# Raw rows turned, centred query weights and a late deviation in cross and masked attention

## The chip, the cores and the metric

The kernel runs on one core of one Trainium2 chip. The metric is the device time of one execution in microseconds, here the median of several runs. The engines are named as in the profile: PE is TensorE (PEld its weight loads), DVE is VectorE, ACT is ScalarE, POOL is GpSimd, SP issues most of the transfers.

## The reference

The program is four layers on x of 32 sequences, 128 rows and 128 columns each, with a context of 96 columns. Each layer is an attention and a feed-forward part; ahead of both stands a layer norm without gain.

```python
def _layernorm(x, axis=-1, eps=1e-05):
    m = jnp.mean(x, axis=axis, keepdims=True)
    v = jnp.var(x, axis=axis, keepdims=True)
    return (x - m) / jnp.sqrt(v + eps)
...
x = x + _L0_xattn_ref(_layernorm(x, axis=-1), ctx_768, L0_xattn_wq, L0_xattn_bq, ...)   # cross, 16 heads of 8, with biases
x = x + _L0_ffn_ref(...)                                                                # routed experts
x = x + _L1_xattn_ref(...)
x = x + _L1_ffn_ref(...)
x = x + _L2_xattn_ref(_layernorm(x, axis=-1), ctx_768, mask_BxS_bk0, L2_xattn_Wq, L2_xattn_Wkv)   # masked, 16 heads of 8
x = x + _L2_ffn_ref(...)
x = x + _L3_xattn_ref(...)
x = x + _L3_ffn_ref(...)
```

What matters here are the queries of layers 0 and 2: the normed rows times the query weights, plus a bias in layer 0, times the row's mask in layer 2. Keys and values come from the context alone.

## The kernel before

Everything stays on the chip in float32: X holds all sequences with their rows on the 128 partitions. The stages follow one another, and inside a stage the work of one sequence, an item, is spread over several ticks of a software pipeline. `attention16` writes cross attention (stage `a0`), masked attention (`a2`) and a causal self-attention (`b2`), which the change leaves as it is. Each engine's program is written out by hand as a list of steps per tick; `item(lag)` is the sequence that a step with that lag works on, so in tick t the step `item(F)` handles sequence t - 1, and `item(L)` sequence t - 2. An engine runs its list strictly in this order, and each step begins with waits on semaphores that other engines raise. `ahead` of the first item the context's first four sequences are loaded; SP loads each further one when a projection has freed its buffer.

One item goes this way. VectorE takes the statistics of its rows (`stats`, `bn_stats` at L267; `aggregate`, L274). GpSimd makes the reciprocal deviation with a power (`rsqrt`, L278 and L280). VectorE subtracts the mean and multiplies by the deviation (`norm`, L287). TensorE turns the rows (`pe_hT`, L404) into PSUM bank FR, ScalarE copies them to `hT` (`a_hT`, L953), and TensorE makes queries, keys and values into the same bank (`pe_qkv`, L415 and L416). VectorE takes them out (`v_qkv`): in cross attention queries and keys with their biases in one instruction (L603), in masked attention the queries times the mask (L606) and the keys by a copy (L608), and then the values (L616 or L619). TensorE turns queries and keys (`pe_turn`, L424), VectorE spreads the keys (`v_kx`, L719), ScalarE copies the queries (`a_qT`, L929). VectorE cuts queries and keys into a high part (`high`, L715) and GpSimd into a low part (`g_low`, L838), which TensorE stacks (`pe_stack_k` and `pe_stack_q`, L430) once the row maxima are there (`v_max`, L727, two halves), and ScalarE casts the stacked queries (`a_qS`, four instructions L943). Scores, exponentials (L966), values (L494), the division (`normed` on GpSimd, L747), the turn back (`v_heads_back`, L755), the output projection (L519 or L521) and the residual (`v_residual`, L761) follow in later ticks. GpSimd adds the output bias to X ahead of the residual (`g_bias`, L871).

VectorE's list in a tick of cross and masked attention is: `v_kx`, `stats`, `high`, `v_heads_back`, `norm`, the route's rows, `v_max` half 0, `aggregate`, `v_heads`, the route, `v_qkv`, `v_residual`, `v_max` half 1. ScalarE's is `a_qT`, `a_qS`, `a_hT`, the route (L2514 among it), `a_kS`, two exponentials. GpSimd's is `rsqrt`, `g_bias`, `g_low`, `normed`, the route.

Cross attention has the route of the following experts hooked into its ticks: VectorE normalises finished rows again (L2256 to L2275), sums the choices and places, and GpSimd scatters the rows by indirect transfers (L2471). The line numbers are those of the kernel before.

Of the kernel before, what the change touches and what calls it, by code (L numbers as in the profile page):

```python
# [23 lines left out]
RING = 4  # L24
# [48 lines left out]
def build(nc, a, out):  # L73
    ctx = ExitStack()
    with ctx:
# [177 lines left out]

        def stat_stages(at):

# [3 lines left out]
            rows_in = X[:].rearrange("t g s d -> t (g s) d")  # L259

            def stats(v, it, hooked=False):
                if due(it.n - RING + 1):
                    v.wait_ge(s_h, at(s_h, it.n - RING + 1))
                if isinstance(it.n, int) and it.n == X_BEGIN * RING:
                    v.wait_ge(x_rest, 16)
                row = rows_in[:, it.n, :] if hooked else X[:, it.g, it.s, :]
                v.bn_stats(bn[:, it.s, :], row).then_inc(s_bn, 1)  # L267
# [40 lines left out]
        def attention16(p, before, kind, post=None):  # L308
# [28 lines left out]
            s_out, s_xb, s_done = sem("out"), sem("xb"), sem("done")  # L337
            stats, aggregate, rsqrt, norm, s_h = stat_stages(at)
            s_added = sem("yd") if causal else s_done
# [57 lines left out]
            def pe_hT(e, it):  # L397
                issued["hT"] += 1
                e.wait_ge(s_h, at(s_h, it.n + 1))
                before_it = it.n - (L - F) + 1  # L400
                if due(before_it):
                    e.wait_ge(s_kx, at(s_kx, before_it))
                    e.wait_ge(s_qT, at(s_qT, before_it))
                e.transpose(FR[:, 0:T], h[:, it.s, :], ident[:, :]).then_inc(s_hps, 1)  # L404

            def pe_qkv(e, it):
# [4 lines left out]
                if causal:  # L411
                    m = e.matmul(FR[:, 0:192], hT[:, it.s, :], w[p + "wqkv"][:, :], start=True, stop=True)
                else:
                    e.wait_ge(s_ctx[it.s], at(s_ctx[it.s], 16 * (it.g + 1)))
                    e.matmul(FR[:, 0:D], hT[:, it.s, :], w[p + "wq"][:, :], start=True, stop=True)  # L415
                    m = e.matmul(FR[:, D:3 * D], ctxT[:, it.s, :], w[p + "wkv"][:, :], start=True, stop=True)  # L416
# [107 lines left out]
            def tensor(e):  # L524
# [6 lines left out]
                if causal:  # L531
                    for item in unrolled(last):
# [28 lines left out]
                        if it := item(O):  # L561
                            pe_out(e, it)
                else:
                    for item in unrolled(last):
                        if it := item(L):
# [28 lines left out]
            def v_qkv(e, it):  # L594
# [4 lines left out]
                e.wait_ge(s_qkv, at(s_qkv, it.n + 1))  # L599
                src = FR[:, 0:2 * D]  # L600
                dst = qk[:, it.s % 2].rearrange("p a h d -> p (a h d)")
                if has_bias:
                    e.tensor_tensor(dst, src, w[p + "bqk"][:, :], ALU.add).then_inc(s_qkf, 1)  # L603
                if masked:

                    e.tensor_scalar(qk[:, it.s % 2, 0].rearrange("p h d -> p (h d)"), FR[:, 0:D],  # L606
                                    keep[:, it.g, it.s:it.s + 1], None, ALU.mult)
                    e.tensor_copy(qk[:, it.s % 2, 1].rearrange("p h d -> p (h d)"), FR[:, D:2 * D])\  # L608
                     .then_inc(s_qkf, 1)
# [147 lines left out]
            def v_residual(e, it):  # L757
# [3 lines left out]
                e.tensor_tensor(X[:, it.g, it.s, :], X[:, it.g, it.s, :], TP[1][:, 0:D], ALU.add).then_inc(s_done, 1)  # L761

            def v_post_rows(e, item):
                if (it := item(O + post["STATS"])) and not causal:
# [3 lines left out]
            def vector(e):  # L768
# [36 lines left out]
                else:  # L805
                    for item in unrolled(last):
                        if it := item(L):
                            v_kx(e, it)
                        if it := item(0):
                            stats(e, it)  # L810
                        if it := item(F + 1):
                            high(e, it)
                        if it := item(O):
                            v_heads_back(e, it)
                        if it := item(1):
                            norm(e, it, h[:, it.s, :])
                        if post:
# [51 lines left out]
            def g_bias(e, it):  # L869
                e.wait_ge(s_h, at(s_h, it.n + 1))  # L870
                e.tensor_tensor(X[:, it.g, it.s, :], X[:, it.g, it.s, :], w[p + "bo"][:, :], ALU.add)\  # L871
                 .then_inc(s_xb, 1)

            def pool(e):
# [16 lines left out]
                if causal:  # L891
# [15 lines left out]
                    return  # L907
                for item in unrolled(last if post else L + 3):
                    if it := item(0):
                        rsqrt(e, it)  # L910
                    if projected and (it := item(1)):
                        g_bias(e, it)
                    if it := item(F + 1):
                        g_low(e, it)
                    if it := item(L + 3):
# [54 lines left out]
            def scalar(e):  # L970
# [26 lines left out]
                else:  # L997
                    for item in unrolled(last if post else L + 3):
# [14 lines left out]
                        if causal and post and (it := item(O + post["STATS"])):  # L1013
                            e.wait_ge(s_added, at(s_added, it.n + 1))
                            post["a_squares"](e, it)
            totals(stats=B, rstd=B, h=B, bn=B, ve=B, hps=B, hT=B, qkv=B, qkf=B * (2 if causal else 1), v=B,
                   hi=B, lo=2 * B, turn=B, kx=B, qT=B, tk=B, kS=B, tq=B, qS=B, s=2 * B, mx=2 * B,
                   st=2 * B, exp=2 * B, av=B, rec=B, values_turned=B, values_normed=2 * B, o=B, out=B, done=B,
                   pad=n_pad)
            if projected and not causal:  # L1020
                totals(xb=B)
            if causal:
                totals(h2=B, ms=4 * B, rope=3 * B, turns=1, fr_read=B, sum=B, rs3=B, gate=B, eg=B, gt=B, yb=B,
                       yd=B, wo_half=1)
# [1811 lines left out]
```

## Time and profile before

| | us |
|---|---|
| median of 3 runs | 1818.85 (1816.59 to 1822.35) |
| the profiled execution | 1818.89 |
| its span on the core | 1817.1 |
| PE busy | 1485.4 (82%) |
| DVE busy | 1285.4 (71%) |
| ACT busy | 975.9 (54%) |
| POOL busy | 856.1 (47%) |

The busy shares are means over stages that are built differently. A stage of attention is read in its timeline: every instruction with its start, its duration and, in brackets, how long its engine sat idle before it and for whom it waited. Instructions of one line that follow each other closely are one row with a count.

### The profile page before, as it was taken

How to read it: one execution, taken by the hardware profiler on the slowest of the kernel's cores; microseconds unless marked ns; L12 is line 12 of the kernel's file. 1: busy time of each engine (PE TensorE's matmuls, PEld its weight loads, DVE VectorE, ACT ScalarE, POOL GpSimd, SP SyncE). 2: the span in 40 equal slices, each digit the busy share in tenths (PEclk: the TensorE clock that was granted, in tenths of full speed). 3: DMA queues.
4: the chain of work that ended last, by engine and by line, in shares of the span. 5: the costliest groups of instructions: out<-in, count | busy, mean ns of one | idle time of the engine just before them, and what ended most of it. 6: DMA issues, size and time to landing. Idle time of an engine off the chain costs nothing. (4 is left out here: it accounts for less than half of the span.)

```text
span 1817.1 us, 37545 instructions
## 1 busy us (share of the span) xinstructions
PE 1485.4 (82%) x11614; PEld 1154.2 (64%) x11614; DVE 1285.4 (71%) x4062; ACT 975.9 (54%) x2017; POOL 856.1 (47%) x1432
## 2 busy tenths in 40 slices
PE   5999967967898999788885999889676999999740
PEld 3666637956687778455552556556476899889630
DVE  4899952257777777688874788888455678888622
ACT  2788834546343343477772788888443444444310
POOL 2446653365110010233225788998544555665426
PEclk9999967989899999699995899999789899999965
DMA  6776116611000000000000000000065000000043
GB/s 209 242 259 230 63 32 212 213 50 39 5 1 1 1 1 1 8 9 8 9 4 1 1 2 1 6 9 9 23 209 173 14 14 14 21 21 17 30 138 90
DMA packets 60975, 108.56 MB, mean 60 GB/s; under 512 B 11715, under 2 KB 49748, under 8 KB 59988
## 3 DMA queue, kind: packets, MB, share of 16 engines
q1 hardware_dynamic: 54644, 93.67, 16.3%
q0 software_dynamic: 6144, 12.60, 2.3%
q8 instruction: 92, 1.51, 0.3%
q14 instruction: 95, 0.78, 0.1%
HBM read 89.72 MB, written 52.17 MB: 78 GB/s over the span
## 5 line engine op out<-in xcount | busy, mean ns | idle before, releaser
L727 DVE TENSOR_REDUCE parts<-PS 128x8 fp32r<-128x1024 f32 x192 | 234.2, 1220 | 51.9 <-PE PS L463 47.7
L966 ACT ACTIVATE P<-PS 128x1024 f32<-128x1024 f32 x192 | 198.3, 1033 | 71.6 <-PE PS L478 71.6
L943 ACT CAST qS<-PS 32x512 fp32r<-32x512 f32 x384 | 220.9, 575 | 8.6 <-PE PS L430 5.3
L1817 DVE SCALAR_TENSOR_TENSOR X<-PS,wt,X 128x128 f32 (+1 forms) x480 | 134.6, 344 | 45.4 <-PE PS L1660 39.0
L1949 ACT ACTIVATE P<-PS,w_f_b 128x512 f32<-128x512 f32 x128 | 88.0, 687 | 141.8 <-PE PS L1641 139.9
L278 POOL TENSOR_TENSOR ve<-mv,eps_t 128x1 f32<-128x1 f32 x160 | 31.9, 200 | 265.4 <-DVE mv L274 265.0
L1660 PEld LDWEIGHTS PS<-w_f_w,P 128*128 128x128 f32 x1024 | 129.3, 192 | 39.8 <-issue 28.0
L1660 PE MATMUL PS<-w_f_w,P 128*128 128x128 f32 x1024 | 141.4, 282 | 13.8 <-DVE X L1817 12.0
L478 PE MATMUL PS<-qS,kS 128*128 128x512 f32 x384 | 149.5, 445 | 1.1 <-ACT P L966 1.0
L430 PE MATMUL PS<-ident_r,parts 128*128 128x128 f32 x768 | 127.3, 295 | 26.1 <-issue 19.3
L430 PEld LDWEIGHTS PS<-ident_r,parts 128*128 128x128 f32 x768 | 106.7, 202 | 50.2 <-issue 35.5
L494 PE MATMUL PS<-P,vx 128*32 128x128 f32 x3072 | 128.0, 287 | 4.4 <-ACT P L966 4.4
L857 POOL TENSOR_TENSOR rrs<-rsq,neg_half 128x20 f32<-128x20 f32 x32 | 113.3, 3539 | 24.3 <-DVE rsq L660 24.3
L463 PE MATMUL PS<-kx,qT 32*128 32x512 f32 x384 | 101.4, 524 | 2.2 <-ACT qT L929 2.2
L494 PEld LDWEIGHTS PS<-P,vx 128*32 128x32 f32 x3072 | 75.0, 112 | 38.7 <-issue 26.5
L280 POOL TENSOR_TENSOR rstd<-ve,neg_half 128x1 f32<-128x1 f32 x160 | 89.3, 558 | 12.5
L838 POOL TENSOR_TENSOR parts<-qk,parts 128x128 fp32r<-128x128 f32 x192 | 85.0, 463 | 7.3 <-DVE parts L715 6.3
L1872 POOL TENSOR_TENSOR ve<-mv,eps_t 128x4 f32<-128x4 f32 x8 | 1.6, 200 | 179.1 <-DVE mv L1728 179.1
L478 PEld LDWEIGHTS PS<-qS,kS 128*128 128x128 f32 x384 | 66.1, 199 | 21.6 <-ACT P L966 16.6
L935 ACT CAST kS<-PS 128x512 fp32r<-128x512 f32 x96 | 56.8, 592 | 37.2 <-PE PS L430 37.2
L2588 POOL DMA_INDIRECT G<-hs,idx x64 | 63.3, 990 | 22.9 <-issue 15.4
L2471 POOL DMA_INDIRECT hs<-hD,idx x64 | 67.2, 1050 | 13.6 <-issue 11.9
(301 smaller groups left out, 4273.6 us busy)
## 6 DMA issues: line engine op xcount, KB each, us to landing
P<-in_f_blob SPq DMA_DIRECT2D x12, 578.0 KB, 4.6
Y<-in_f_blob SPq DMA_DIRECT2D x11, 578.0 KB, 4.9
ctxT<-in_ctxT SPq DMA_DIRECT2D x128, 48.0 KB, 1.7
tok<-hs SPq DMA_DIRECT2D x46, 128.0 KB, 3.0
hs<-yo SPq DMA_DIRECT2D x46, 128.0 KB, 3.7
P<-in_f_blob SPq DMA_DIRECT2D x12, 450.0 KB, 4.1
Y<-in_f_blob SPq DMA_DIRECT2D x11, 450.0 KB, 4.3
w_f_w<-in_f_w SPq DMA_DIRECT2D x2, 1024.0 KB, 5.6
```

Source lines behind the costliest of these rows:

```text
L280: q.tensor_tensor(rstd[:, it.s, :], ve[:, it.s, :], neg_half[:, 0:1], ALU.pow).then_inc(s_rs, 1)
L430: m = e.matmul(TP[which][:, g * T:(g + 1) * T], parts[:, it.s, which, 4 * g:4 * g + 4, :, :].rearrange("p h c d -> p (h c d)"), ident_r[:, ...
L463: m = e.matmul(S_ps[:, i, :], qT[r:r + 32, it.s, :], kx[r:r + 32, it.s % 2, :, :].rearrange("p j t -> p (j t)"), start=not causal, stop=True)
L478: m = e.matmul(ST_ps[:, i, :], kS[:, it.s % 2, g, :], qS[:, it.s % 2, g, :, :].rearrange("p j t -> p (j t)"), start=not causal, stop=True)
L494: m = e.matmul(OB[32 * g:32 * g + 32, pair * T:(pair + 1) * T], vx[:, it.s, 128 * j + 32 * g:128 * j + 32 * g + 32], P[:, it.s % 2, 4 * g ...
L727: e.tensor_reduce(parts[:, it.s, 0, 8 * half:8 * half + 8, 3, 0], S_ps[:, :, :].rearrange("p i (j t) -> p (i j) t", t=T), AXX, ALU.max)\
L857: e.tensor_tensor(rrs[:, :], rsq[:, :], neg_half[:, 0:n_heads], ALU.pow).then_inc(s_rs3, 1)
L943: m = e.copy(qS[r, it.s % 2, :, j, :], TP[0][r, :].rearrange("p (g t) -> p g t", g=4))
L966: e.activation(P[:, it.s % 2, 8 * half:8 * half + 8, :].rearrange("p h t -> p (h t)"), ST_ps[:, :, :].rearrange("p j n -> p (j n)"), ACT.E ...
L1660: m = e.matmul(YP[(n_steps * b + x) % 2][:, s * T:(s + 1) * T], lhs, w2[:, x, t * D:(t + 1) * D], start=(t == 0), stop=(t == tiles - 1))
L1817: m = e.scalar_tensor_tensor(out=X_s, in0=rows, scalar=wt[:, b, s, x:x + 1], in1=X_s, op0=ALU.mult, op1=ALU.add)
L1949: e.activation(gt[:, (x % 2) * tiles + t, :], ZP[i % 4][:, :], ACT.Gelu if kind == "gelu" else ACT.Relu, bias=b1[:, x, t:t + 1]).then_inc( ...
```

## The change

In cross and masked attention the rows are no longer normed ahead of the projection. `pe_hT` turns the raw rows of X. So that the mean falls out, the query weights are centred once per stage: `pe_column_sums` multiplies a matrix of ones by the weights into bank OB, and `v_centre` subtracts a 128th of it from the weights on VectorE; the first projection waits for that. The deviation is multiplied in when `v_qkv` takes the queries out of PSUM: in cross attention one instruction does deviation and bias for the queries and a second adds the bias of the keys, in masked attention the instruction for the queries multiplies by the deviation and the mask. `v_qkv` now waits for the deviation (`rstd`). The step `norm` leaves VectorE's list, and the ring of the statistics is freed by `v_qkv` instead. `g_bias`, which writes to X, waits for the turn and the statistics. GpSimd's list becomes `g_low`, `g_bias`, `rsqrt`, `normed`, the route.

```diff
+            stats, aggregate, rsqrt, norm, s_h = stat_stages(at, None if causal else s_qkf)
...
-                e.wait_ge(s_h, at(s_h, it.n + 1))
+                if causal:
+                    e.wait_ge(s_h, at(s_h, it.n + 1))
+                elif kind == "cross" and isinstance(it.n, int) and it.n == X_BEGIN * RING:
+                    e.wait_ge(x_rest, 16)
                 before_it = it.n - (L - F) + 1
                 if due(before_it):
                     e.wait_ge(s_kx, at(s_kx, before_it))
                     e.wait_ge(s_qT, at(s_qT, before_it))
-                e.transpose(FR[:, 0:T], h[:, it.s, :], ident[:, :]).then_inc(s_hps, 1)
+                rows = h[:, it.s, :] if causal else X[:, it.g, it.s, :]
+                e.transpose(FR[:, 0:T], rows, ident[:, :]).then_inc(s_hps, 1)
+
+            def pe_column_sums(e):
+                e.matmul(OB[:, 0:D], ones[:, :], w[p + "wq"][:, :], start=True, stop=True).then_inc(s_centred, 1)
...
+                    if isinstance(it.n, int) and it.n == 0:
+                        e.wait_ge(s_centred, at(s_centred, 2))
...
+                    pe_column_sums(e)
...
                 e.wait_ge(s_qkv, at(s_qkv, it.n + 1))
-                src = FR[:, 0:2 * D]
-                dst = qk[:, it.s % 2].rearrange("p a h d -> p (a h d)")
+                e.wait_ge(s_rs, at(s_rs, it.n + 1))
+                q, k = (qk[:, it.s % 2, which].rearrange("p h d -> p (h d)") for which in range(2))
                 if has_bias:
-                    e.tensor_tensor(dst, src, w[p + "bqk"][:, :], ALU.add).then_inc(s_qkf, 1)
+                    e.scalar_tensor_tensor(out=q, in0=FR[:, 0:D], scalar=rstd[:, it.s, :], in1=w[p + "bqk"][:, 0:D],
+                                           op0=ALU.mult, op1=ALU.add)
+                    e.tensor_tensor(k, FR[:, D:2 * D], w[p + "bqk"][:, D:2 * D], ALU.add).then_inc(s_qkf, 1)
                 if masked:
 
-                    e.tensor_scalar(qk[:, it.s % 2, 0].rearrange("p h d -> p (h d)"), FR[:, 0:D],
-                                    keep[:, it.g, it.s:it.s + 1], None, ALU.mult)
-                    e.tensor_copy(qk[:, it.s % 2, 1].rearrange("p h d -> p (h d)"), FR[:, D:2 * D])\
+                    e.tensor_scalar(q, FR[:, 0:D], rstd[:, it.s, :], keep[:, it.g, it.s:it.s + 1],
+                                    ALU.mult, ALU.mult)
+                    e.tensor_copy(k, FR[:, D:2 * D])\
                      .then_inc(s_qkf, 1)
...
+            def v_centre(e):
+
+                e.wait_ge(s_centred, at(s_centred, 1))
+                e.scalar_tensor_tensor(out=w[p + "wq"][:, :], in0=OB[:, 0:D], scalar=-1.0 / D, in1=w[p + "wq"][:, :],
+                                       op0=ALU.mult, op1=ALU.add).then_inc(s_centred, 1)
...
                             stats(e, it)
+                            if isinstance(it.n, int) and it.n == 0:
+                                v_centre(e)
                         if it := item(F + 1):
                             high(e, it)
                         if it := item(O):
                             v_heads_back(e, it)
-                        if it := item(1):
-                            norm(e, it, h[:, it.s, :])
...
             def g_bias(e, it):
-                e.wait_ge(s_h, at(s_h, it.n + 1))
+                e.wait_ge(s_hps, at(s_hps, it.n + 1))
+                e.wait_ge(s_bn, at(s_bn, it.n + 1))
                 e.tensor_tensor(X[:, it.g, it.s, :], X[:, it.g, it.s, :], w[p + "bo"][:, :], ALU.add)\
                  .then_inc(s_xb, 1)
...
                 for item in unrolled(last if post else L + 3):
+                    if it := item(F + 1):
+                        g_low(e, it)
+                    if projected and (it := item(1)):
+                        g_bias(e, it)
                     if it := item(0):
                         rsqrt(e, it)
-                    if projected and (it := item(1)):
-                        g_bias(e, it)
-                    if it := item(F + 1):
-                        g_low(e, it)
                     if it := item(L + 3):
                         normed(e, it)
```

## Rows read from the trace of the kernel before

**Rows 1.** Timeline, masked attention, 842 to 850 us (start, us, engine, line, operation, [idle before])
```profile
842.89 0.35 DVE L606 TENSOR_SCALAR qk<-PS,keep 128x128 f32<-128x128 f32 x1 [0.63 <-POOL parts L838]
...
843.74 1.22 DVE L727 TENSOR_REDUCE parts<-PS 128x8 fp32r<-128x1024 f32 x1
...
844.88 0.68 DVE L719 TENSOR_TENSOR kx<-PS,jmask 128x512 fp32r<-128x512 f32 x1
...
845.79 2.34 ACT L943 CAST qS<-PS 32x512 fp32r<-32x512 f32 x4
...
846.72 0.14 PEld L404 LDWEIGHTS PS<-ident,h 128*128 128x128 f32 x1 [0.34 <-DVE h L287]
...
848.15 0.27 ACT L953 COPY hT<-PS 128x128 f32<-128x128 f32 x1
...
848.80 0.60 PE L416 MATMUL PS<-w_a_wkv,ctxT 128*128 128x256 f32 x2
...
849.53 0.35 DVE L606 TENSOR_SCALAR qk<-PS,keep 128x128 f32<-128x128 f32 x1 [0.44 <-PE PS L416]
```

**Rows 2.** Timeline, cross attention with the route, 121.5 to 129.5 us
```profile
122.06 0.42 DVE L603 TENSOR_TENSOR qk<-PS,w_a_bqk 128x256 f32<-128x256 f32 x1 [0.30 <-PE PS L416]
...
122.79 1.22 DVE L727 TENSOR_REDUCE parts<-PS 128x8 fp32r<-128x1024 f32 x1
...
125.41 0.30 DVE L287 TENSOR_SCALAR h<-X,mv,rstd 128x128 f32<-128x128 f32 x1
...
125.63 0.28 DVE L2256 BATCH_NORM_STATS2 bnD<-X 128x6 f32<-128x128 f32 x1
...
127.20 0.27 ACT L953 COPY hT<-PS 128x128 f32<-128x128 f32 x1
127.37 0.27 ACT L2514 COPY hT<-PS 128x128 f32<-128x128 f32 x1
...
128.01 0.60 PE L416 MATMUL PS<-w_a_wkv,ctxT 128*128 128x256 f32 x2
...
128.75 0.42 DVE L603 TENSOR_TENSOR qk<-PS,w_a_bqk 128x256 f32<-128x256 f32 x1
```

**Rows 3.** Timeline, cross attention ahead of the route, 41 to 66 us
```profile
55.50 0.43 DVE L603 TENSOR_TENSOR qk<-PS,w_a_bqk 128x256 f32<-128x256 f32 x1 [0.62 <-PE PS L416]
...
62.02 0.42 DVE L603 TENSOR_TENSOR qk<-PS,w_a_bqk 128x256 f32<-128x256 f32 x1 [0.62 <-PE PS L416]
```

**Rows 4.** Timeline, the starts of cross and of masked attention
```profile
13.10 0.29 DVE L267 BATCH_NORM_STATS2 bn<-X 128x6 f32<-128x128 f32 x1
...
15.23 0.45 PE L404 MATMUL PS<-ident,h 128*128 128x128 f32 x1 [15.23 <-DVE h L287]
...
730.69 0.29 DVE L267 BATCH_NORM_STATS2 bn<-X 128x6 f32<-128x128 f32 x1 [1.36 <-issue]
...
732.78 0.45 PE L404 MATMUL PS<-ident,h 128*128 128x128 f32 x1 [4.37 <-DVE h L287]
...
733.66 0.80 PE L415 MATMUL PS<-w_a_wq,hT 128*128 128x128 f32 x2 [0.43 <-ACT hT L953]
...
734.25 1.06 PE L416 MATMUL PS<-w_a_wkv,ctxT 128*128 128x256 f32 x2
...
735.35 0.35 DVE L606 TENSOR_SCALAR qk<-PS,keep 128x128 f32<-128x128 f32 x1 [2.62 <-PE PS L416]
```

**Rows 5.** Page's groups (busy, mean ns), then single lines (ns min/median/max)
```profile
L1817 DVE SCALAR_TENSOR_TENSOR X<-PS,wt,X 128x128 f32 (+1 forms) x480 | 134.6, 344 | 45.4 <-PE PS L1660 39.0
...
L2272 DVE TENSOR_SCALAR hD<-Y,rsD x32: 271/275/506, 1058.2 to 1306.3; 128x128 f32<-128x128 f32 x32
...
L2275 DVE TENSOR_SCALAR hD<-X,mvD,rsD x64: 324/333/1987, 65.8 to 1720.8; 128x128 f32<-128x128 f32 x64
```

**Rows 6.** Timeline, end of masked attention, 935 to 941 us
```profile
939.17 0.86 POOL L838 TENSOR_TENSOR parts<-qk,parts 128x128 fp32r<-128x128 f32 x2 [2.38 <-DVE parts L715]
939.24 0.47 DVE L287 TENSOR_SCALAR h<-X,mv,rstd 128x128 f32<-128x128 f32 x1
```

## What the change was forecast to do

> **What bounds the kernel now.** I read the page's costliest groups first, for prices, and then the timeline, once at the start of each of the two stages that the change touches (cross attention from 13 us, masked attention from 731 us) and once in a stretch of each in which one item is finished per tick. In such a stretch the reader should look for the closed loop: which instruction's end starts which, until the same instruction comes round again.
>
> In masked attention it closes as follows [rows 1]. VectorE's first instruction of `v_qkv` (L606) starts at 842.89; behind it in VectorE's order stand the two copies, the residual, and the second row maximum L727, which runs from 843.74 to 844.96. Behind that is `kx` (L719, to 845.56), which releases ScalarE's `qT`, and the same maximum releases the second stack on TensorE. Right after that ScalarE makes its four casts into `qS` (L943, 845.79 to 848.13), and only behind them, in ScalarE's own order, the copy `hT` (L953, 848.15). The copy releases the query projection L415, the key and value projection follows (L416, to 849.40), and its end starts the next L606 at 849.53. The round takes 6.64 us and no step in it waits for the normalised rows: the turn of `h` (L404) was issued at 846.72, and its result lies there until ScalarE has finished the casts at 848.13. VectorE idles for 0.44 us ahead of it, until L416 has ended.
>
> Cross attention has the same loop [rows 2], with two differences that its rows price. It makes queries and keys in one instruction (L603) instead of two: from L603 at 122.06 to the maximum at 122.79 are 0.73 us, where masked attention takes 843.74 - 842.89 = 0.85 us. And ScalarE makes the route's copy (L2514) behind `hT`, 0.17 us behind the start of L953 (127.20 and 127.37). Before the route runs, its period is 62.02 - 55.50 = 6.52 us [rows 3]; with 0.12 for the second instruction that gives masked attention's 6.64, and with 0.17 for the copy it gives 6.69, the period from 122.06 to 128.75 [rows 2]. Three periods out of one loop is my main evidence that this loop, and neither VectorE's nor GpSimd's sum, sets both stages.
>
> **The change, part by part.** Working against the profiled execution's 1818.89 us, of which 1817.1 are the span; the median of the runs shown is 1818.85, the same for this purpose. I call 0.3% (5.5 us) about what a measurement of this kernel can tell from no change.
>
> Normalisation off VectorE: 32 instructions of 0.30 us [rows 2] in each stage go. In both stages they lie between `heads_back` and the first maximum, beside ScalarE's casts, off the loop. Gain in steady state: nothing. The cover is ScalarE's 2.34 us of casts [rows 1]; without it the turn's wait for `h`, 0.34 us [rows 1], would be the gain.
>
> Turning raw rows: the turn can be issued up to 0.34 us earlier and waits just as long for ScalarE. Nothing in steady state.
>
> Query's instruction in cross attention: L603 becomes a scalar_tensor_tensor on 128 columns and a tensor_tensor on 128. The nearest scalar_tensor_tensor from PSUM takes 344 ns [rows 5], L606 takes 0.35 [rows 1], so the pair should take what masked attention's pair takes: +0.12 us on the loop per tick (0.85 - 0.73). VectorE's order puts this ahead of the residual and the maximum, so it is not covered. Below it could only be nothing if VectorE were late anyway, which is a rival below.
>
> Query's instruction in masked attention: one more scalar read per partition. A tensor_scalar with one such scalar has a median of 275 ns (L2272), one with two 333 ns (L2275) [rows 5]: +0.06 us, between 0 and that.
>
> The wait on `rstd` in `v_qkv`: the value is ready a tick earlier, so nobody is late; but the wait is one more, the fourth, on VectorE's queue, directly behind the one that the projection releases. With a single wait the instruction starts 0.04 us after L416's end (734.25 + 1.06 = 735.31, start 735.35) [rows 4]; with three, 0.13 us (849.40 to 849.53) [rows 1]. Two further waits cost 0.09; one further lies between 0 and 0.10, and I take 0.07, because it stands behind the projection's wait and not ahead of it. Everything behind `v_qkv` in VectorE's order is late by that: residual, maximum, `kx`.
>
> GpSimd's order: `g_low` now starts behind `high` instead of behind `rstd` and the bias, earlier in the tick, and with it the values `normed`. The stacks that read the low parts are issued behind the turn and wait for the maximum as well, so nothing on the loop moves; in ticks of the route where GpSimd was late a few hundredths come back, which I leave out. The bias now waits for the turn, issued earlier in the tick; no more than order.
>
> Centring, once per stage: a 128x128 matmul and a scalar_tensor_tensor. In return the first item needs no statistics before its turn. In masked attention VectorE starts at 730.69, when the pads are ready [rows 4]; TensorE can start then with the column sums and turn one matmul later, 0.4 us by the stage's first matmuls (two of L415 in 0.80), at 731.1, against 732.78 before: -1.7 us. The weights are centred by some 731.6 (0.5 for the matmul, 0.1 for the wait, 0.35 for an instruction like L606), no later than the copied turn (731.1 + 0.9, since L415 comes 0.88 behind the turn now), so that is hidden. In cross attention the turn goes from 15.23 to 13.10 + 0.4 = 13.5: -1.7 us. If the centring were the later of the two, half of that would be lost.
>
> Sum: cross attention 31 periods x (0.12 + 0.07) = +5.9; masked attention 31 x (0.06 + 0.07) = +4.0; starts -3.4. Together **+6.5 us, 1825.4 us**. With every unknown at its low end (no price for the wait and the scalar): 31 x 0.12 - 3.4 = +0.3, 1819.2. At the high end (0.10 and 0.06, half the gain at the starts): 31 x 0.22 + 31 x 0.16 - 1.7 = +10.1, 1829.0.
>
> **The port that VectorE shares with GpSimd.** One turn of masked attention shows VectorE's normalisation at 0.47 us instead of 0.30 while GpSimd made a low part (L287 at 939.24, two of L838 in 0.86 us from 939.17) [rows 6]. Up to now `g_low` mostly runs beside `v_qkv` and the second maximum, which read PSUM. After the change it runs behind `high`, in cross attention beside the route's own normalisation (L2275) and its small sums over SBUF. Each could lose up to 0.2 us in a tick with the route. VectorE's spare time in such a tick is between none (128.75, no idle) and 0.30 (122.06) [rows 2], plus what the removed normalisation frees (0.22, the step from L287 at 125.41 to the next instruction at 125.63).
> The Trainium skill ("SBUF — State Buffer", section "SBUF: two separate sides") says that VectorE and GpSimd hold one pair of ports exclusively, for a whole instruction, so that the later one blocks when VectorE uses both ports or has two SBUF inputs. By that rule the trace agrees (0.47 against 0.30), and the move of `g_low` would speak against this change. The sum above does without it.
>
> **The rivals.**
> 1. *Shared port*: in half of cross attention's 31 periods VectorE is late by 0.2 us more and becomes the bound there: +6.5 + 3.1 = +9.6, 1828.5. It decides from the point where the losses exceed the spare time, 0.22 to 0.5 us. For it: the 0.47. Against: that spare time.
> 2. *No more than the split*: the fourth wait is taken while the projection still runs, and the second scalar costs nothing: +0.3, 1819.2. The change then does away with work that cost nothing, and neither gains nor loses.
> 3. *VectorE's sum is the bound* (the other side): row 128.75 shows no idle ahead of L603. If VectorE's work set both periods, a tick would lose 0.22 and gain 0.12 in cross attention, 0.06 in masked: 31 x -0.10 + 31 x -0.16 - 3.4 = -11.5, 1807.4; in cross attention alone, with masked attention's +4.0, it is -2.5, 1816.4. It decides where VectorE comes to `v_qkv` later than 0.14 us after L416's end. Against: 128.01 + 0.60 = 128.61 to 128.75 is 0.14, as behind the idle ticks; the 0.44 us of idle in masked attention; and the three periods that add up.
> 4. *The turn is on the loop*: if ScalarE's copy `hT` were released by the turn and not by the casts, up to 0.34 us of each period would come off: 62 x -0.34 + 9.9 - 3.4 = -14.6, 1804. Against: the copy starts 0.02 us behind the last cast.
>
> **How the numbers follow.** The forecast has a chance of 0.53, rival 1 0.10, rival 2 0.20, rival 3 0.12 (a third of it in cross attention alone), rival 4 0.05. The predicted time is the forecast's, 1825.4; its own range is 1819.2 to 1829.0. For 8 in 10 I go down to 1814, which leaves out rivals 3 and 4 but for 1816.4, 0.13, and up to 1831, above which I put 0.04. Slower by over 0.3% begins at 1824.3: four fifths of the forecast (0.42) and rival 1, together 0.52. Within 0.3%: rival 2, the rest of the forecast and rival 3 in cross attention alone, 0.35. Faster by over 0.3%: what is left of rivals 3 and 4, 0.13.
>
> **What would show it.** In the profile of the changed kernel: masked attention's period 6.77 and cross attention's 6.88 with the route, measured from one `v_qkv` to the next; `hT` still starting right behind the fourth cast; masked attention's first projection L415 1.7 us earlier after the stage's start; 0.2 us from the projection's end to `v_qkv`. I am wrong if the periods stay at 6.64 and 6.69 or fall, if `hT` no longer follows the casts, or if VectorE is found without idle time ahead of `v_qkv` in most ticks of cross attention.

## The result, and the profile after

The changed kernel takes 1824.62 us (median of 10 runs, 1820.14 to 1830.31), the kernel before 1818.55 (10 runs, 1814.26 to 1822.35): a ratio of 1.0033, 95% interval 1.0022 to 1.0043, so 4.0 to 7.8 us slower. The prediction was 1825.4.

The timeline of masked attention after, over one turn of the loop (start, us, engine, line, operation, idle before):

```profile
846.09 0.41 DVE L621 TENSOR_SCALAR qk<-PS,rstd,keep 128x128 f32<-128x128 f32 x1 [0.80 <-PE PS L428]
...
847.00 1.22 DVE L742 TENSOR_REDUCE parts<-PS 128x8 fp32r<-128x1024 f32 x1
...
849.05 2.34 ACT L965 CAST qS<-PS 32x512 fp32r<-32x512 f32 x4
...
849.89 0.33 PE L411 MATMUL PS<-ident,X 128*128 128x128 f32 x1
...
851.41 0.27 ACT L975 COPY hT<-PS 128x128 f32<-128x128 f32 x1
...
852.06 0.60 PE L428 MATMUL PS<-w_a_wkv,ctxT 128*128 128x256 f32 x2
...
852.86 0.41 DVE L621 TENSOR_SCALAR qk<-PS,rstd,keep 128x128 f32<-128x128 f32 x1 [0.80 <-PE PS L428]
```

It is the loop of [rows 1], a little longer in two places. From `v_qkv` to the maximum are 847.00 - 846.09 = 0.91 us, 0.85 before. From the projection's end (852.06 + 0.60 = 852.66) to the next `v_qkv` are 0.20 us, 0.13 before. The rest stands: the raw rows' turn (L411) lies finished at 850.22, and the copy `hT` starts at 851.41, right behind the fourth cast. VectorE idles 0.80 us where it idled 0.44 to 0.63: the removed normalization has become idle time.

Cross attention with the route, the same view:

```profile
122.73 0.35 DVE L616 SCALAR_TENSOR_TENSOR qk<-PS,rstd,w_a_bqk 128x128 f32<-128x128 f32 x1 [0.38 <-PE PS L428]
123.00 0.28 DVE L618 TENSOR_TENSOR qk<-PS,w_a_bqk 128x128 f32<-128x128 f32 x1
...
123.59 1.22 DVE L742 TENSOR_REDUCE parts<-PS 128x8 fp32r<-128x1024 f32 x1
...
126.15 0.88 POOL L859 TENSOR_TENSOR parts<-qk,parts 128x128 fp32r<-128x128 f32 x2 [2.44 <-DVE parts L730]
...
126.72 0.36 DVE L2362 TENSOR_TENSOR tmp<-located,selc 128x32 f32<-128x32 f32 x1
...
128.82 0.60 PE L428 MATMUL PS<-w_a_wkv,ctxT 128*128 128x256 f32 x2
...
129.62 0.35 DVE L616 SCALAR_TENSOR_TENSOR qk<-PS,rstd,w_a_bqk 128x128 f32<-128x128 f32 x1 [0.17 <-PE PS L428]
```

The two instructions and what follows take 123.59 - 122.73 = 0.86 us to the maximum, where [rows 2] shows 0.73, and the gap behind the projection is again 0.20. The period is 129.62 - 122.73 = 6.89 us, 6.69 before. VectorE still idles 0.17 and 0.38 us ahead of `v_qkv`.

The two starts:

```profile
13.36 0.77 PE L414 MATMUL PS<-w_a_wq,ones 128*128 128x128 f32 x2 [13.36 <-DVE region L2744]
...
13.91 0.42 PE L411 MATMUL PS<-ident,X 128*128 128x128 f32 x1
...
14.16 0.29 DVE L781 SCALAR_TENSOR_TENSOR w_a_wq<-PS,w_a_wq 128x128 f32<-128x128 f32 x1 [0.59 <-PE PS L414]
...
14.44 1.28 ACT L975 ACT_TABLE_LOAD   x1 [14.44 <-PE PS L411]
...
15.73 0.27 ACT L975 COPY hT<-PS 128x128 f32<-128x128 f32 x1
...
17.74 0.35 DVE L616 SCALAR_TENSOR_TENSOR qk<-PS,rstd,w_a_bqk 128x128 f32<-128x128 f32 x1 [2.81 <-PE PS L428]
...
735.83 0.29 DVE L269 BATCH_NORM_STATS2 bn<-X 128x6 f32<-128x128 f32 x1 [1.36 <-issue]
...
737.11 0.80 PE L427 MATMUL PS<-w_a_wq,hT 128*128 128x128 f32 x2 [0.43 <-ACT hT L975]
...
737.70 1.06 PE L428 MATMUL PS<-w_a_wkv,ctxT 128*128 128x256 f32 x2
...
738.80 0.41 DVE L621 TENSOR_SCALAR qk<-PS,rstd,keep 128x128 f32<-128x128 f32 x1 [1.52 <-PE PS L428]
```

In masked attention the first projection comes 737.11 - 735.83 = 1.28 us behind the stage's start, against 2.97 in [rows 4]: -1.7. In cross attention the first `v_qkv` comes at 17.74; it came at 19.08: -1.3. The centring (14.16 to 14.45) ends ahead of the copy.

The profiled execution of after is one of its longer ones, 1828.73, 9.8 us over that of before. Some 4 of them, beyond the longer periods, lie where masked attention fills, and TensorE's granted clock stayed at its lower level for longer there. The stage starts at 730.69 before and at 735.83 after. Stretches of 10 us (busy time of PE, PEld, DVE, ACT and POOL, then the granted clock: 0.50 is 1.2 GHz, 1.00 is 2.4), before:

```profile
755.00:765.00 10.00, 9.46 (x69) 6.03 (x68) 7.25 (x16) 6.79 (x12) 2.83 (x8) 0.82 0.04 12
```

and after:

```profile
755.00:765.00 10.00, 9.26 (x44) 6.07 (x43) 5.24 (x11) 6.58 (x12) 2.48 (x6) 0.50 0.03 7
765.00:775.00 10.00, 10.00 (x57) 6.15 (x57) 5.53 (x12) 5.77 (x11) 2.16 (x6) 0.50 0.02 5
775.00:785.00 10.00, 9.02 (x84) 5.66 (x82) 7.58 (x17) 7.35 (x14) 3.41 (x10) 0.90 0.02 7
```

Before has left the lower level within the stretch from 755, some 25 to 35 us into the stage; after leaves it in the stretch from 775, some 40 to 50 us in. The change is not shown to cause that: over the 14 profiled kernels of this study, with and without the change, the fourth interval between two `v_qkv` of this fill is anywhere from 6.1 to 9.8 us (before 6.88, after 9.48; the kernel before with one added wait 9.49, the kernel after with GpSimd's old order 7.60). So the steady periods below carry the argument, and the time is judged by the medians.

### The profile page after: what moved, and what is told of

Read it like the earlier page. It is cut to its first block and busy times, and to the rows that moved or that the text cites. A ratio compares the mean times of both kernels' runs of the same rounds, so it can differ in the third digit from the quotient of the medians.

```text
span 1826.9 us, 37555 instructions
## 1 busy us (share of the span) xinstructions
PE 1488.0 (81%) x11618; PEld 1156.3 (63%) x11618; DVE 1276.6 (70%) x4032; ACT 975.7 (53%) x2017; POOL 858.5 (47%) x1432
```

## The experiments

Each kernel was timed 5 to 13 times beside the kernel before. Periods are means from one `v_qkv` to the next, cross attention from the ninth to the last item (with the route), masked attention from the ninth to the 28th; the gap is the median from the projection's end to `v_qkv` in masked attention.

| kernel | median us | ratio to before (95%) | cross | masked | gap |
|---|---|---|---|---|---|
| before | 1815.9 to 1818.6 in the sets | | 6.70 | 6.65 | 0.14 |
| after | 1824.62 | 1.0033 (1.0022 to 1.0043) | 6.88 | 6.78 | 0.21 |
| e1, wait ahead of the maximum | 1820.88 | 1.0019 (1.0006 to 1.0033) | 6.82 | 6.71 | 0.14 |
| e2, GpSimd's old order | 1822.84 | 1.0032 (1.0015 to 1.0049) | 6.89 | 6.78 | 0.21 |
| e3, before, GpSimd's new order | 1820.84 | 1.0021 (1.0007 to 1.0035) | 6.78 | 6.65 | 0.14 |
| e4, before, split alone | 1822.35 | 1.0028 (1.0015 to 1.0041) | 6.82 | 6.71 | 0.14 |
| e8, waits swapped | 1818.57 | 1.0015 (1.0002 to 1.0028) | 6.81 | 6.71 | 0.14 |
| e11, before, wait alone | 1822.44 | 1.0019 (1.0006 to 1.0032) | 6.77 | 6.72 | 0.21 |
| e5, before, copy behind two casts | 1812.78 | 0.9985 (0.9971 to 0.9998) | 6.95 | 6.38 | 0.14 |
| e6, after, copy behind two casts | 1807.69 | 0.9955 (0.9937 to 0.9974) | 6.95 | 6.38 | 0.21 |
| e7, e6 and e1 | 1810.80 | 0.9965 (0.9949 to 0.9980) | 7.06 | 6.38 | 0.14 |
| e9, e8, copy behind three casts | 1801.32 | 0.9911 (0.9891 to 0.9930) | 6.61 | 6.23 | 0.14 |
| e10, before, copy behind three casts | 1798.51 | 0.9900 (0.9877 to 0.9922) | 6.61 | 6.21 | 0.14 |
| e12, e9 with GpSimd's old order | 1793.54 | 0.9864 (0.9840 to 0.9887) | 6.57 | 6.23 | 0.14 |

**The split alone (e4)**, in the kernel before:

```diff
-                    e.tensor_tensor(dst, src, w[p + "bqk"][:, :], ALU.add).then_inc(s_qkf, 1)
+                    e.scalar_tensor_tensor(out=dst[:, 0:D], in0=FR[:, 0:D], scalar=ones[:, 0:1],
+                                           in1=w[p + "bqk"][:, 0:D], op0=ALU.mult, op1=ALU.add)
+                    e.tensor_tensor(dst[:, D:2 * D], FR[:, D:2 * D], w[p + "bqk"][:, D:2 * D],
+                                    ALU.add).then_inc(s_qkf, 1)
...
-                                    keep[:, it.g, it.s:it.s + 1], None, ALU.mult)
+                                    ones[:, 0:1], keep[:, it.g, it.s:it.s + 1], ALU.mult, ALU.mult)
```

> The kernel before, with only the form of the new instructions behind the projection: in the cross attention the one sum over query and key becomes a product with a column of ones and a sum on the query half and a sum on the key half; in the masked attention the query's product takes a second scalar column, of ones. What is computed stays the same, no wait is added, and the normalization ahead of the turn stays. The theory (the split costs 0.12 us a turn of the loop in the cross attention, the second scalar 0.06 us in the masked one, and the added wait the rest): periods 6.69 + 0.12 = 6.81 and 6.645 + 0.06 = 6.705, the time 31 x (0.12 + 0.06) = 5.6 us over the kernel before. Rival (the added wait alone makes the loss, and the instructions' length is hidden): periods 6.69 and 6.645, no change of time.

The periods are 6.82 and 6.71: +0.12 and +0.06, as expected. Masked attention's query instruction (timeline):

```profile
843.35 0.60 PE L416 MATMUL PS<-w_a_wkv,ctxT 128*128 128x256 f32 x2
...
844.09 0.41 DVE L609 TENSOR_SCALAR qk<-PS,ones,keep 128x128 f32<-128x128 f32 x1 [0.62 <-POOL parts L841]
```

It takes 0.41 us where L606 takes 0.35 [rows 1], and the gap stays at 0.14. The time, 2.7 to 7.5 us over before, holds the expected 5.6. This kernel still has the normalization.

**The wait alone (e11)**, one line in the kernel before:

```diff
                 e.wait_ge(s_qkv, at(s_qkv, it.n + 1))
+                e.wait_ge(s_rs, at(s_rs, it.n + 1))
```

> The kernel before with one line added: a wait of VectorE for the deviation, always already fulfilled, directly behind its wait for the projection. Nothing else. The theory (a wait dispatched after the last arrival costs 0.07 us a turn): gap 0.14 to 0.21 us, periods 6.69 to 6.76 and 6.645 to 6.715, time 62 x 0.07 = 4.3 us above the kernel before, which with the 5.6 us of the split and some 3 us less at the starts is the whole change. Rival: gap and periods as before.

```profile
841.84 0.60 PE L416 MATMUL PS<-w_a_wkv,ctxT 128*128 128x256 f32 x2
...
842.64 0.35 DVE L607 TENSOR_SCALAR qk<-PS,keep 128x128 f32<-128x128 f32 x1 [0.69 <-POOL parts L839]
```

The instruction is as short as before, and the gap is 842.64 - 842.44 = 0.20 us. Both periods grow by 0.07, and the time, 1.1 to 5.8 us over before, holds the 4.3 expected. Here and in e4 the trace names GpSimd's low parts as releaser, for which one of the waits ahead stands; that the gap to the projection's end is the same turn after turn says that the projection came last.

**The wait ahead of the maximum (e1), and the two waits swapped (e8)**, in the kernel after; e1:

```diff
                 e.wait_ge(s_qkv, at(s_qkv, it.n + 1))
-                e.wait_ge(s_rs, at(s_rs, it.n + 1))
...
+                        if it := item(F):
+                            e.wait_ge(s_rs, at(s_rs, it.n + 1))
                         if it := item(L):
                             v_max(e, it, 0)
```

> The kernel after, with one edit: VectorE's wait for the deviation stands ahead of the first maximum of the same turn, and no longer between the projection's arrival and the first instruction that reads it. The theory (a fourth wait in the gap behind the projection costs 0.07 us on the loop that sets the period): the gap from the end of the second projection to VectorE's first instruction goes back from 0.21 to 0.14 us, the periods from 6.88 and 6.78 to about 6.81 and 6.71, and the time by 62 x 0.07 = 4 us, to about 1820. But the wait then stands ahead of the maximum, which is on the same loop: if a wait costs its time wherever it stands on the loop, the gap ahead of the maximum grows by the same 0.07 and the periods stay at 6.88 and 6.78, the time within 1 us of the kernel after. Rival (the wait is free and the longer gap comes from elsewhere): the gap behind the projection stays at 0.21 us and the time does not change.

e8:

```diff
-                e.wait_ge(s_qkv, at(s_qkv, it.n + 1))
                 e.wait_ge(s_rs, at(s_rs, it.n + 1))
+                e.wait_ge(s_qkv, at(s_qkv, it.n + 1))
```

> The kernel after, with two lines swapped: the wait for the deviation stands directly ahead of the wait for the projection instead of directly behind it. The number of waits ahead of the first instruction stays four. The theory that only a wait behind the last arrival costs (it is dispatched after that arrival; one ahead of it is dispatched while the engine waits anyway): gap 0.14 us, periods 6.81 and 6.71, time 4 us below the kernel after, as in the run with the wait moved ahead of the maximum. Rival as the prediction had it (a fourth wait costs its time by being one more): gap 0.21 us, periods 6.88 and 6.78, no change of time.

Timeline of e8:

```profile
843.34 1.23 DVE L742 TENSOR_REDUCE parts<-PS 128x8 fp32r<-128x1024 f32 x1 [0.38 <-PE PS L475]
...
845.32 0.60 PE L428 MATMUL PS<-w_a_wkv,ctxT 128*128 128x256 f32 x2
...
846.06 0.41 DVE L621 TENSOR_SCALAR qk<-PS,rstd,keep 128x128 f32<-128x128 f32 x1 [0.72 <-PE PS L428]
```

With all four waits there the gap is 846.06 - 845.92 = 0.14 us. So it is not the number of waits that costs, but what stands behind the one that is fulfilled last: 0.07 us. Ahead of the maximum (e1) the wait is free as well; there VectorE idles anyway, 0.38 us for the scores in the first row. By the medians, two lines in another order give back over half of the change's loss, +2.6 us instead of +6.1; the two intervals overlap at the edge.

The place in the list is not the whole rule. Some waits show in the trace as instructions of their own. L612 and L613 are the two swapped lines (count, ns min/median/max, first and last start); in after L612 is the projection's wait and L613 the deviation's:

```profile
L612 DVEq EVENT_SEMAPHORE  x60: 21/21/21, 31.1 to 954.4; - x60
L613 DVEq EVENT_SEMAPHORE  x64: 21/50/50, 15.6 to 954.4; - x64
```

and in e8 the other way round:

```profile
L612 DVEq EVENT_SEMAPHORE  x60: 21/21/21, 27.4 to 945.7; - x60
L613 DVEq EVENT_SEMAPHORE  x64: 21/50/50, 17.5 to 946.6; - x64
```

`v_qkv` runs 64 times, 32 in each stage. In 60 of these turns four waits are written, the low parts' first, and both kernels have the same two wait instructions. In after both start right ahead of the last `v_qkv` (954.4, the instruction 954.5); in e8 the deviation's (945.7) is over while VectorE still waits for the projection (946.6). In the first two turns of each stage only the two swapped waits are written, and only the second of them has an instruction; the first has none, so VectorE's compute instruction must carry it itself. There the order pays the other way: in after, with the projection's wait first, the gap of masked attention's first turn is 738.80 - 738.76 = 0.04 us (rows of the starts above), and in e8, with it last, 735.30 - 735.19 = 0.11 us:

```profile
734.30 0.89 PE L428 MATMUL PS<-w_a_wkv,ctxT 128*128 128x256 f32 x2
...
735.30 0.41 DVE L621 TENSOR_SCALAR qk<-PS,rstd,keep 128x128 f32<-128x128 f32 x1 [1.05 <-PE PS L428]
```

So what costs is each wait instruction that VectorE still has to pass once the last arrival is there: the gap is 0.04 us with none, 0.11 to 0.14 with one, 0.21 with two. All four waits with the projection's written first were not run; an estimate from 0.04 and 0.14 is up to 0.10 us a turn less.

e8 and e4 also answer another question. They differ in the normalization, which e4 still makes, in the waits, in the rows that are turned, and in GpSimd's order, which moves no period where the normalization is gone (e2 below). Query instructions, gap and periods are the same (6.81 and 6.71 against 6.82 and 6.71). So taking 0.30 us of work a turn off VectorE moved the periods by nothing.

**GpSimd's order (e2 in the kernel after, e3 in the kernel before).** e2, and e3 the other way round:

```diff
-                    if it := item(F + 1):
-                        g_low(e, it)
-                    if projected and (it := item(1)):
-                        g_bias(e, it)
                     if it := item(0):
                         rsqrt(e, it)
+                    if projected and (it := item(1)):
+                        g_bias(e, it)
+                    if it := item(F + 1):
+                        g_low(e, it)
```

> The kernel after, with GpSimd's calls back in the order of before: deviation, output bias, low parts. The theory (GpSimd's order lies beside the loop through both projections): periods 6.88 and 6.78 to within 0.02, the time within 2 us of the kernel after. Rival of the prediction (VectorE and GpSimd hold each other up, and the low parts now lie beside VectorE's work on the loop): the periods come back by 0.05 to 0.15 in the cross attention, the time falls by 2 to 6 us.

> The kernel before, with only GpSimd's calls in the new order: low parts, output bias, deviation. The theory: nothing on the loop reads what GpSimd writes within its slack, periods 6.69 and 6.645 as before, the time within 2 us of the kernel before. Rival: the deviation now comes behind the low parts and VectorE's normalization, which reads it, stands later in VectorE's row and holds the maximum behind it: periods longer by up to 0.1, the time 3 to 6 us longer.

In the kernel after the order does nothing to the periods. In the kernel before it costs 0.08 us a period in cross attention, 23 x 0.08 = 1.8 us of the 1.3 to 6.4 measured, so e3's theory missed. The rival named the wrong reason, a late deviation: VectorE does not idle ahead of the normalization (last column below). The groups of VectorE from 120 to 220 us (busy us, mean ns) show it, in the kernel before:

```profile
L287 DVE TENSOR_SCALAR h<-X,mv,rstd 128x128 f32<-128x128 f32 x15 | 4.5, 303 | 0.0
...
L2338 DVE TENSOR_TENSOR tmp<-located,selc 128x32 f32<-128x32 f32 x4 | 0.6, 156 | 0.0
```

and in e3:

```profile
L287 DVE TENSOR_SCALAR h<-X,mv,rstd 128x128 f32<-128x128 f32 x15 | 7.4, 491 | 0.0
...
L2338 DVE TENSOR_TENSOR tmp<-located,selc 128x32 f32<-128x32 f32 x4 | 1.4, 355 | 0.0
```

With the low parts beside it, each normalization takes 0.19 us longer. That is the hold of [rows 6], now in every turn. The Trainium skill's rule ("SBUF — State Buffer", section "SBUF: two separate sides") says that VectorE and GpSimd hold the ports they share one at a time; the trace agrees (491 ns beside the low parts, 303 without). The change removes the very instruction on which most of this hold would fall, and what remains, the 0.36 us of `tmp` in one turn of four, lay in idle time.

**The copy of the turned rows behind two casts (e5 before, e6 after, e7 with e1).** The edit, the same in all three; `a_qS` now takes which of its four casts to make:

```diff
                         if it := item(L + 1):
-                            a_qS(e, it)
+                            a_qS(e, it, range(0, 2))
                         if it := item(F):
                             a_hT(e, it)
                         if post:
                             post["a_route"](e, item, O)
                         if it := item(L + 1):
+                            a_qS(e, it, range(2, 4))
+                        if it := item(L + 1):
                             a_kS(e, it)
```

> The kernel before, with ScalarE's copy of the turned rows (and the route's beside it) put between the second and the third of the four query casts, instead of behind the fourth. The theory (the loop that sets the period runs first maximum, keys, four casts, copy of the turned rows, projections, VectorE's sums, first maximum): the copy, and the projections behind it, come 2 x 0.58 = 1.17 us sooner, until VectorE's own row is next: in the masked attention its 0.63 us of idle time ahead of the sums, less the 0.27 us by which the copy makes the casts end later, leave 0.36 us a turn, so a period of about 6.28 and 11 us in all; in the cross attention with the route VectorE idles 0.0 to 0.3 us there, and between no gain and 0.2 us a turn is expected. Time 1800 to 1808. Rival (VectorE's sum of work, or the turn itself, sets the period): no period changes by more than 0.05, the time stays within 3 us of the kernel before.

> The kernel after, with the same cut: ScalarE's copy of the turned rows (and the route's) between the second and the third query cast. The theory: VectorE no longer has the normalization, so it idles longer ahead of the sums (0.80 us in the masked attention, 0.16 to 0.40 in the cross attention with the route); less the 0.27 us of later casts that leaves 0.5 us a turn in the masked attention (period about 6.25) and 0 to 0.3 in the cross attention: 16 to 25 us below the kernel after, 1800 to 1808, and no longer above the same cut made in the kernel before by the 6 us that separate the two kernels now. That would be where the removed normalization is paid out: only when the loop through both projections is no longer the bound. Rival (the added work and wait behind the projection cost their time in any order): 6 us above the cut in the kernel before.

> The kernel after with the cut, and VectorE's wait for the deviation ahead of the first maximum instead of behind the projection's arrival. If the loop through the projections still sets the period, another 0.07 us a turn, 4 us in all, below the cut alone; if VectorE's own row sets it now, the wait costs its dispatch wherever it stands, and nothing changes.

Masked attention's period falls to 6.38 in all three, with and without the normalization, the split and the wait: 0.27 and 0.40 us below before and after, but not to 6.28 or 6.25. The loop was the right one, but a third limit came first. ScalarE and the turn in e6:

```profile
842.14 1.16 ACT L966 CAST qS<-PS 32x512 fp32r<-32x512 f32 x2
...
843.10 0.33 PE L411 MATMUL PS<-ident,X 128*128 128x128 f32 x1
...
843.52 0.27 ACT L977 COPY hT<-PS 128x128 f32<-128x128 f32 x1 [0.22 <-PE PS L411]
843.81 1.17 ACT L966 CAST qS<-PS 32x512 fp32r<-32x512 f32 x2
```

ScalarE now idles 0.22 us ahead of `hT` for the turn, which TensorE issues too late for it, and so its two last casts come late too. In cross attention, where VectorE has little idle time to give, the period even grows, to 6.95 in e5 and e6; what makes it grow is not shown. So e5's time missed the 1800 to 1808 expected, and e6's lies at its edge. That they do not differ there, nor in masked attention, says that e6's lead over e5 (their intervals overlap at the edge) is not paid by the removed normalization in the steady ticks; the starts are 3 us of it. The wait's place is worth nothing any more (e7): the loop behind it is not the limit. Its mean of 7.06 in cross attention holds one single interval of 10.14 us; the others are those of e6.

**Behind three casts (e9 after with e8's swap, e10 before).** The edit is that of e6 with `range(0, 3)` and `range(3, 4)`.

> The kernel after with the two waits swapped, and ScalarE's copy of the turned rows (and the route's) put between the third and the fourth query cast, one place later than in the cut before. In that cut ScalarE stood 0.22 us ahead of the copy in the masked attention, for TensorE's turn, which had become the last to arrive. Behind the third cast the turn is there already, and the projections still come 0.58 us sooner. The theory (the loop through both projections sets the period until ScalarE's own row does): masked period 6.71 - 0.58 = 6.13 by the projections' loop, 6.38 - 0.22 = 6.16 by ScalarE's row, so about 6.16 to 6.2, 16 us in all below the swap alone; cross attention with the route, where VectorE's idle time of about 0.2 to 0.4 is the limit, 6.6 to 6.7, 2 to 6 us. Time 1796 to 1802. Rival (some third row sets 6.38 in the masked attention): 6.38 stays and the time is that of the earlier cut, about 1808.

> The kernel before with the same later cut alone (copy between third and fourth query cast). The theory: masked period about 6.2 here as well, since ScalarE's row and not VectorE's is then the limit (VectorE's idle time of 0.63 us less 0.27 would allow 6.28); cross attention with the route, where VectorE still carries the normalization of 0.3 us, little gained: 6.6 to 6.75. Time 1801 to 1807, 3 to 7 us above the same cut in the kernel with the change. Rival (the removed normalization is worth nothing even then): within 1.5 us of that kernel.

ScalarE in masked attention of e9:

```profile
845.11 1.02 ACT L990 ACTIVATE P<-PS 128x1024 f32<-128x1024 f32 x1 [0.88 <-PE PS L490]
...
846.28 1.75 ACT L966 CAST qS<-PS 32x512 fp32r<-32x512 f32 x3
...
848.04 0.27 ACT L977 COPY hT<-PS 128x128 f32<-128x128 f32 x1
...
848.33 0.58 ACT L966 CAST qS<-PS 32x512 fp32r<-32x512 f32 x1
...
851.33 1.03 ACT L990 ACTIVATE P<-PS 128x1024 f32<-128x1024 f32 x1 [0.88 <-PE PS L490]
```

The turn is there in time, ScalarE's row has no idle time but the 0.88 us between the exponentials, and its round, 851.33 - 845.11 = 6.22 us, is the period. Both kernels are about 17 to 20 us faster than before. But e10 does not lie 3 to 7 us above e9: its median is 2.8 us below, under the 1801 to 1807 expected, and the two intervals overlap. My theory that the removed normalization is paid out once the loop is shorter fell: in cross attention both periods are 6.61. VectorE's row from 120 to 220 us, busy 96.7 us in e9 and 97.8 in e10, is nearly full in both: what e9 saves with the normalization it pays in part for the split and for `tmp`, at 0.36 us.

**The same with GpSimd's old order (e12)**, the edit of e2 made in e9:

> The kernel of the swapped waits and the later cut, with GpSimd's calls back in the order of before. With the later cut VectorE is busy 96.7 of 100 us in the cross attention with the route and idles nowhere ahead of the sums in three turns of four, so a hold of VectorE by GpSimd now has a price that it could not have before. One hold shows: VectorE's product of the route (tmp) takes 0.36 us instead of 0.16 in one turn of four, with GpSimd's low parts beside it. The theory: with the old order that product is back at 0.16 us, the mean period of the cross attention with the route falls from 6.60 by 0.20 / 4 = 0.05, 1 us over 23 turns, and the time stays within 2.5 us of 1801. Rival (the hold is more than that one row: the whole of the 0.1 us a turn that VectorE should have gained over the same cut in the kernel before): the mean period falls by 0.1 or more, the time by 3 us or more. In the masked attention nothing changes by either (6.23).

`tmp` from 120 to 220 us in e9 (groups, busy us and mean ns):

```profile
L2366 DVE TENSOR_TENSOR tmp<-located,selc 128x32 f32<-128x32 f32 x4 | 1.4, 357 | 0.0
```

and in e12:

```profile
L2366 DVE TENSOR_TENSOR tmp<-located,selc 128x32 f32<-128x32 f32 x4 | 0.6, 154 | 0.0
```

The hold goes, and the period in cross attention falls by 0.04, from 6.61 to 6.57: 0.9 us over 23 turns, as the theory had it. The time fell by 8 us, to 1793.54, far more than that and than the 2.5 us expected at most; the rival's 0.1 us a turn did not come either. The profiled spans differ by 3.3 us (1792.3 against 1795.6), of which 2.7 lie in the filling of masked attention, where the fourth interval was 9.13 us in e9 and 6.29 in e12. e9's profiled execution is its fastest, 3.9 us below its median, so the spans can't show the rest of the 8, which is not located; the two were also timed in different sets. e12 has the lowest median, 0.9864 of before, some 24 us: the change, the waits in the other order, the copy one cast earlier, and GpSimd as it was. Against e10, the same cut without the change, its period is 0.04 us shorter in cross attention and 0.02 longer in masked, and the intervals of the times overlap: that the change pays beside this cut is not shown.

## Why the prediction was right, and where it was not

The time lies 0.8 us from the forecast, and the loop it was read from is the one that sets both stages: the periods forecast, 6.88 and 6.77, are 6.88 and 6.78.

- *Normalization off VectorE, nothing*: shown by e8 against e4, with e2 for GpSimd's order. The prediction did not see the other side of it: the removed instruction is the one that GpSimd's new order would have lengthened by 0.19 us (e3).
- *Split, +0.12 and +0.06*: shown by e4, +0.12 and +0.06.
- *The wait, +0.07*: the size is shown by e11 (+0.07 in both stages), but the step that priced it missed. It counted: two further waits cost 0.09, so one costs up to 0.10. e8 has four and pays nothing for the fourth. What counts is that it stood behind the wait fulfilled last, which the prediction gave only as its reason for choosing within the range. Nor are the 0.09 us between [rows 4] and [rows 1] the price of two waits: in before the first turns have no wait instruction to pass once the projection has ended, the later ones have one (L599, 60 times, 50 ns), and after's first turn has two waits written and still 0.04 us.
- *Starts, -1.7 each*: masked attention -1.7, as forecast; cross attention -1.3. There the turn came at 13.91 us, not at 13.5: TensorE's column sums began at 13.36, behind VectorE's L2744, and not at 13.10, and the turn followed 0.55 us later where 0.4 was taken. ScalarE's table load (1.28 us) lies between the turn and the copy in both kernels and explains nothing of it.
- *The sum, +6.5*: from the after's rows it is 31 x 0.19 + 31 x 0.13 - 3.0 = +6.9; the medians give +6.1.
- *Rival 1, the shared port*: the hold exists, but its cost here was nothing (e2 against after), since it fell into VectorE's idle time. *Rival 2*: refuted by e4 and e11. *Rival 3*: refuted by e8 against e4 and by the idle time ahead of `v_qkv`. *Rival 4*: the turn was not on the loop; it came onto it only when e5 and e6 drew the copy forward (0.22 us idle ahead of `hT`).

Open: why the granted clock of the fill rises early in one execution and late in another, why cross attention's period grows in e5 and e6, and some 5 of e12's 8 us.

## What to carry to other kernels

Follow the loop from end to start until it closes, and price an edit by what it puts on that loop: 0.30 us a turn taken off beside it gained nothing, 0.07 us put on it cost some 4 us. Write the waits so that no wait instruction is left behind the one that is fulfilled last: of four, writing that one last was enough; of two, writing it first was better. When the loop is known, look for the step in it that waits only for its place in an engine's list: here ScalarE's copy behind a fourth cast that it does not need, worth 17 to 20 us, where the change cost 4 to 8.

## What the runs showed of the hardware

A wait already fulfilled cost VectorE 0.07 us when its own instruction stood behind the last arrival (after, e11), and nothing when it stood ahead of it (e8, e1). Of two waits the one written first had no instruction of its own; with the last arrival's there the gap was 0.04 us, in the other order 0.11 (first turns of after and e8). A second scalar column in a 128x128 tensor_scalar out of PSUM cost 0.06 us (0.35 to 0.41). A normalization in SBUF beside GpSimd's low parts took 491 ns instead of 303, and a 128x32 product 355 to 358 instead of 154 to 162 (e3, after and e9 against before, e2 and e12).
